# Moving ten expert units of the last mixture beside the second LSTM, summing experts in PSUM, and narrowing the filler matmuls of the recurrent steps

**Profile.** One profiled execution on the slowest core, in us unless ns is written; L12 is line 12 of the kernel. 1 busy time (PEld: TensorE's weight loads), 2 busy tenths in 40 slices (PEclk: granted clock), 3 DMA queues, 4 the chain that ended last, 5 costly groups with the idle time before them and its releaser, 6 DMA issues.

```text
span 1568.1 us, 38236 instructions
## 1 busy us (share of the span) xinstructions
PE 1244.0 (79%) x15842; PEld 900.8 (57%) x15842; DVE 873.1 (56%) x1515; ACT 682.4 (44%) x1428; POOL 144.9 (9%) x152
## 2 busy tenths in 40 slices
PE   8999645898878887247768799197997899979977
PEld 3444213676756767146666688196754666768723
DVE  2212797897866886688771333243332456433378
ACT  3444895433323331036666544253333354435445
POOL 1000000122111212300000000503001000000000
PEclk9999867888867887569889899598998899989889
DMA  1210000011111011523321210112000000000033
GB/s 55 109 48 0 8 12 1 34 36 35 49 48 49 30 43 44 141 50 86 97 78 40 99 48 1 44 43 70 3 0 6 9 14 13 16 7 1 1 139 124
DMA packets 79887, 67.99 MB, mean 43 GB/s; under 512 B 55906, under 2 KB 71266, under 8 KB 75906
## 3 DMA queue, kind: packets, MB, share of 16 engines
q1 hardware_dynamic: 78658, 63.76, 13.3%
q0 software_dynamic: 1088, 2.20, 0.5%
HBM read 45.92 MB, written 20.02 MB: 42 GB/s over the span
## 4 chain that ended last, share of the span: by engine, by line
PE 60%; issue 8%; DVE 7%; ACT 5%; DMA 2%; POOL 1%; ACTq 1%; SPq 0%; DVEq 0%; POOLq 0%
PE banks L794 7%; PE banks L833 5%; PE banks L768 4%; PE banks L1616 4%; PE banks L1611 4%; PE banks L2303 4%; PE banks L2333 3%; PE banks L1621 3%; ACT arena L1505 2%; PE banks L1429 2%; PE banks L2169 2%; PE banks L1411 2%; PE banks L2308 2%; PE banks L2174 2%; PE banks L2342 2%
## 5 line engine op out<-in xcount | busy, mean ns | idle before, releaser
L2370 ACT ACTIVATE arena<-banks 128x512 f32<-128x512 f32 x128 | 76.3, 597 | 119.0 <-PE banks L2333 62.9
L946 DVE SCALAR_TENSOR_TENSOR arena<-banks,qkv_weights,arena 128x496 f32<-128x496 f32 (+2 forms) x192 | 122.6, 707 | 7.6 <-ACT arena L883 7.6
L794 PEld LDWEIGHTS banks<-value_weights_by_tap,arena 128*128 128x128 f32 x1024 | 119.4, 194 | 11.0 <-issue 10.9
L794 PE MATMUL banks<-value_weights_by_tap,arena 128*128 128x128 f32 x1024 | 119.8, 277 | 0.0
L833 PE MATMUL banks<-arena 128*32 128x32 f32 x6144 | 79.7, 218 | 48.4 <-issue 39.0
L303 PE MATMUL banks<-arena 128*128 128x512 f32 x224 | 106.0, 601 | 10.6 <-DVE arena L356 7.0
L295 PE MATMUL banks<-arena 128*128 128x512 f32 x224 | 108.7, 618 | 6.9 <-DMA arena<-in_x 6.9
L833 PEld LDWEIGHTS banks<-arena 128*32 128x32 f32 x6144 | 73.0, 130 | 68.7 <-issue 54.4
L883 ACT ACTIVATE arena<-banks,qkv_weights 128x512 f32<-128x512 f32 x64 | 43.9, 687 | 121.6 <-PE banks L768 121.6
L356 DVE SCALAR_TENSOR_TENSOR arena<-banks,arena 128x512 f32<-128x512 f32 x48 | 34.0, 709 | 93.9 <-PE banks L303 79.8
L335 ACT ACTIVATE arena<-banks,arena 128x512 f32<-128x512 f32 x80 | 54.4, 688 | 64.0 <-PE banks L295 63.8
(11 more groups left out here) (308 smaller groups left out, 2513.3 us busy)
## 6 DMA issues: line engine op xcount, KB each, us to landing
values<-arena SPq DMA_DIRECT2D x8, 1024.0 KB, 5.4
arena<-values SPq DMA_DIRECT2D x8, 1024.0 KB, 6.1
arena<-moe_b_gate SPq DMA_DIRECT2D x8, 1024.0 KB, 4.9
arena<-in_moe_a_w SPq DMA_DIRECT2D x1, 4116.0 KB, 13.1
arena<-mix_gate SPq DMA_DIRECT2D x4, 1024.0 KB, 5.7
arena<-in_mix_w SPq DMA_DIRECT2D x5, 514.5 KB, 3.6
reads<-arena SPq DMA_DIRECT2D x8, 256.0 KB, 2.3
systems<-arena SPq DMA_DIRECT2D x32, 64.0 KB, 2.3
```

The source lines that it names most:

```text
L794: mm = pe.matmul(v_bank(n)[:, j * P:(j + 1) * P], earlier_by[back][:, g * P:(g + 1) * P], tap_v[:, 3 - back, :], start=(back == 0), stop=( ...
L946: dve.scalar_tensor_tensor(out=dst[:, :, back:T], in0=src[:, :, 0:T - back], scalar=tap, in1=dst[:, :, back:T], op0=ALU.mult, op1=ALU.add) ...
L2370: act.activation(dst, bank[u % 2][:, :], ACT.Copy).then_inc(s_ae, 1)
```

**Starting point.**

| what | value |
| --- | --- |
| time, median of 3 runs | 1574.55 us (1574.08 to 1575.14) |
| profiled execution: its own time / span | 1569.87 us / 1568.1 us |
| busy share of the span | TensorE 79%, VectorE 56%, ScalarE 44%, GpSimd 9% |
| granted TensorE clock over the span | 0.868 of full speed |
| granted clock, 910 to 970 us (first LSTM) and 1090 to 1170 us (GRU) | 1.00 |
| granted clock, 1420 to 1480 us (second LSTM) | 1.00 |
| granted clock, 1480 to 1488 us (routing matmuls of the last mixture) | 0.50 |
| last VectorE instruction ends, transfer of the result behind it | 1563.85 us, then 4.2 us to the end of the span |
| GpSimd product of 128x512 float32, elsewhere in the kernel | 1,144 ns |

**Computes.**

```python
# LSTM step (layers 0 and 1)
a = xw_t + prev_h @ Wh
i = sigmoid(a[:, :Hd]); f = sigmoid(a[:, Hd:2*Hd])
o = sigmoid(a[:, 2*Hd:3*Hd]); g = tanh(a[:, 3*Hd:])
next_c = f * prev_c + i * g
next_h = o * tanh(next_c)

# GRU step (layer 1)
Z = sigmoid(xz + H @ Whz.T + bhz); R = sigmoid(xr + H @ Whr.T + bhr)
H_tilda = tanh(xh + R * H @ Whh.T + bhh)
H_new = Z * H + (1.0 - Z) * H_tilda

# last mixture: 8 experts, top 2 for each token
logits = xf @ w_router
top_vals, top_idx = top_k(logits, 2)
probs = softmax(top_vals, axis=-1)
h = square(relu(einsum('nc,ecd->ned', xf, w1)))
y_all = einsum('ned,edc->nec', h, w2)
out = sum(take(y_all, top_idx) * probs[:, :, None], axis=1)

x = x + attn(gru(x, cond))       # layer 1
x = x + last_mixture(lstm(x, cond))
```

**Patch.** The last mixture goes by tiles of 8 time steps. As soon as the second LSTM has finished a tile, that tile's gates are computed inside the following steps (logits and a transpose on TensorE, up to two small VectorE instructions in each step, a sigmoid of a difference in place of softmax). Ten of the 32 units run inside steps 19 to 31: up matmul, relu, and two GpSimd products, then the down matmul one unit later; these steps have no unread matmul. The other 22 units follow the LSTM: relu and square on ScalarE, the product with the gate on VectorE ahead of the down matmul. The eight down matmuls of a tile accumulate in one PSUM bank, and the residual is added once for each tile. Expert weights come in one load. The unread matmul of both LSTMs is 384 columns for steps 0 to 5 and 192 from step 6; in the GRU the first one stays at 256 columns, the second is 128 columns in odd steps and absent in even ones. The old `token_gates`, and in `moe` the strided sum, are removed.

```diff
-        def lstm(use, w_dram, hs, start, work_free, pair_done=None):
+        def lstm(use, w_dram, hs, start, work_free, pair_done=None, beside=None):
...
@@ -1579,6 +1570,8 @@
                                       ALU.add).then_inc(s_c, 1)
                     if pair_done and p == 1 and t > 1:
                         pair_done["vector"](dve, t // 2 - 1)
+                    if beside:
+                        beside["vector"](dve, t)
                     dve.wait_ge(s_so, u + 1)
                     dve.wait_ge(s_tc, u + 1)
                     dve.tensor_tensor(hidden_of(t), sig[p][:, 2 * B:3 * B], tanh_c[p], ALU.mult).then_inc(s_h, 1)
...
@@ -1603,6 +1596,8 @@
                     act.activation(sig[p][:, 2 * B:3 * B], gate_of(O, t), ACT.Sigmoid, bias=bias[:, O:O + 1]).then_inc(s_so, 1)
                     act.wait_ge(s_c, u + 1)
                     act.activation(tanh_c[p], gc[1 - p][:, B:2 * B], ACT.Tanh).then_inc(s_tc, 1)
+                    if beside:
+                        beside["scalar"](act, t)
...
-                def keep_clock():
-                    pe.matmul(bank[7][:, 0:TILE - 2 * B], ident[:, :], residual[:, 0:TILE - 2 * B], start=True, stop=True,
+                def keep_clock(columns):
+                    pe.matmul(bank[7][:, 0:columns].rearrange("p (k n) -> p k n", k=4), ident[:, :],
+                              ones[:, 0:columns // 4].unsqueeze(1).to_broadcast([P, 4, columns // 4]), start=True, stop=True,
                               skip_group_check=True)
                 for semaphore, value in start:
@@ -1637,9 +1633,12 @@
                     hidden(O, t, h, s_go)
                     if q + 1 < T // 2:
                         coming = (F, I) if t % 2 == 0 else (G, O)
-                        keep_clock()
+                        if not (beside and t >= FIRST_TICK):
+                            keep_clock(6 * B if t < 6 else 3 * B)
                         for gate in coming:
                             inputs(gate, q + 1)
+                    if beside:
+                        beside["tensor"](pe, t)
                     if pair_done and t % 2 == 0 and t > 0:
                         pair_done["tensor"](pe, q - 1)
                 if pair_done:
...
+        FIRST_TICK = 19
+        UNIT_TICKS = [t for t in range(FIRST_TICK, T) if t % 8 != 0 and t % 8 != 6]
...
-                def keep_clock():
-                    pe.matmul(bank[7][:, 0:2 * P].rearrange("p (k n) -> p k n", k=2), ident[:, :],
-                              ones[:, :].unsqueeze(1).to_broadcast([P, 2, P]), start=True, stop=True, skip_group_check=True)
+                def keep_clock(k):
+                    pe.matmul(bank[7][:, 0:k * P].rearrange("p (k n) -> p k n", k=k), ident[:, :],
+                              ones[:, :].unsqueeze(1).to_broadcast([P, k, P]), start=True, stop=True, skip_group_check=True)
                 pe.wait_ge(s_yc, ROUTED)
                 pe.wait_ge(s_gru_w, 16)
@@ -2187,13 +2117,14 @@
                     h = cond[:, :] if t == 0 else hidden_of(t - 1)
                     hidden(R, t, h, s_gr)
                     hidden(Z, t, h, s_gz_)
-                    keep_clock()
+                    keep_clock(2)
                     pe.wait_ge(s_rh, t + 1)
                     hidden(H, t, rh[p], s_gh)
                     if more:
                         for gate in ((R, Z) if p == 0 else (H,)):
                             inputs(gate, q + 1)
-                    keep_clock()
+                    if p == 1:
+                        keep_clock(1)
                     if p == 0 and q + 2 < GROUPS:
                         unsort(pe, q + 2)
                 pe.wait_ge(s_h, T)
...
-        s_lb, LB = lstm(1, a["lstm_b_w"], tok(1), [(s_att, TILES)], (s_gru, GRU))
-        load_first_experts(MOE_B, (15, 16), a["moe_b_w"], (s_att, TILES))
-        moe_b_gates, moe_b_transposes = token_gates(tok(1), (s_lb, LB), router_w[:, E8:2 * E8], 2,
-                                  scratch["moe_b_gate"])
-        s_mbx, MB = moe(MOE_B, tok(1), residual, hidden=(11, 12), spread=(13, 14), weights=(15, 16), work=17,
-                        hidden_act="relu2", w_dram=a["moe_b_w"],
-                        spread_src=lambda e: scratch["moe_b_gate"][e].rearrange("g n -> (g n)").partition_broadcast(P),
-                        src_ready=(s_lb, LB), gates_ready=moe_b_gates, prefetched=True,
-                        transpose_gates=moe_b_transposes, by_step=True)
-        finish(residual, s_mbx, MB)
+        states_b = tok(1)
+        experts_b = tok(10).rearrange("p (e w) -> p e w", w=2 * P)
+        rel = [dtile(tok(11), k) for k in range(4)]
+        hid_b = [dtile(tok(16), k) for k in range(4)]
+        spread_b = [arena[:, 12 + 2 * k:14 + 2 * k, :].rearrange("p a n -> p (a n)").rearrange("p (e n) -> p e n", n=TILE)
+                    for k in range(2)]
+        gate_work = tok(17).rearrange("p (k n) -> p k n", n=4 * E8 * E8)
+        (s_w, s_g, s_hb, s_r, s_a, s_y, s_c, s_acc) = mixture_semaphores
+        H0, A0, Y0, C0, ACC0 = MIX.E * 4 * MIX.C, MIX.E * 4 * MIX.C, MIX.E * 4, MIX.E * 4, MIX.E * 4
+        W0, G0 = 16 * MIX.loads(1), [16 * (MIX.loads(k) - (k == 0)) for k in range(2)]
+        UNITS = TILES * E8
+        BESIDE = len(UNIT_TICKS)
+        s_lg = sem("gate_logits_ready_then_gates_transposed")
+        s_st = sem("token_gate_steps")
+        s_gsb = sem("tile_gates_stored")
+        GATE_STEPS = 11
+        def relus(u):
+            return u + 1 if u < BESIDE else BESIDE + 2 * (u - BESIDE) + 2
+        def wait_gated(engine, u):
+            if u < BESIDE:
+                engine.wait_ge(s_c, C0 + 2 * u + 2)
+            else:
+                engine.wait_ge(s_a, A0 + u - BESIDE + 1)
+        def up_bank(u):
+            return bank[6] if u < BESIDE else bank[(u - BESIDE) % 4]
+        def down_bank(n):
+            return bank[(7, 7, 4, 5)[n]]
+        def gate_logits(pe, n):
+            wait(pe, s_r, min(BESIDE, sum(t <= 8 * n + 8 for t in UNIT_TICKS)))
+            for j in range(4):
+                g = 4 * n + j
+                mm = pe.matmul(bank[6][:, j * E8:(j + 1) * E8], states_b[:, g * P:(g + 1) * P], router_w[:, E8:2 * E8],
+                               start=True, stop=True, skip_group_check=True)
+            mm.then_inc(s_lg, 1)
+        def gates_to_rows(pe, n):
+            wait(pe, s_r, min(BESIDE, sum(t <= 8 * n + 14 for t in UNIT_TICKS)))
+            pe.wait_ge(s_st, n * GATE_STEPS + 10)
+            pe.transpose(bank[6][0:4 * E8, 0:P], gate_work[:, 5, 0:4 * E8], ident[:, :]).then_inc(s_lg, 1)
+        def gate_part(dve, n, part):
+            at = n * GATE_STEPS + 2 * part
+            by_token = [P, 4, E8]
+            logits = gate_work[:, 0, 0:4 * E8].rearrange("p (j e) -> p j e", e=E8)
+            more, same = (gate_work[:, k, :].rearrange("p (j e o) -> p j e o", e=E8, o=E8) for k in (1, 2))
+            rank, kept, gap = (gate_work[:, 3, k * 4 * E8:(k + 1) * 4 * E8].rearrange("p (j e) -> p j e", e=E8)
+                               for k in range(3))
+            both = gate_work[:, 4, 0:4]
+            part_of = gate_work[:, 4, 32:32 + 4 * E8].rearrange("p (j e) -> p j e", e=E8)
+            gate = gate_work[:, 5, 0:4 * E8].rearrange("p (e j) -> p j e", j=4)
+            shape = [P, 4, E8, E8]
+            mine, other = logits.unsqueeze(3).to_broadcast(shape), logits.unsqueeze(2).to_broadcast(shape)
+            if part == 0:
+                dve.wait_ge(s_lg, 2 * n + 1)
+                dve.tensor_copy(gate_work[:, 0, 0:4 * E8], bank[6][:, 0:4 * E8]).then_inc(s_st, 1)
+                dve.wait_ge(s_st, at + 1)
+                dve.tensor_tensor(more, other, mine, ALU.is_gt).then_inc(s_st, 1)
...
+            elif part == 5:
+                dve.wait_ge(s_ract, ROUTE_SCALAR + n + 1)
+                dve.scalar_tensor_tensor(out=gate, in0=rank, scalar=1.5, in1=part_of, op0=ALU.is_lt,
+                                         op1=ALU.mult).then_inc(s_st, 1)
+            else:
+                dve.wait_ge(s_lg, 2 * n + 2)
+                wait(dve, s_gsb, 16 * n)
+                dve.tensor_copy(gate_work[0:4 * E8, 5, 4 * E8:4 * E8 + P], bank[6][0:4 * E8, 0:P]).then_inc(s_st, 1)
+        def gate_sigmoid(act, n):
+            act.wait_ge(s_st, n * GATE_STEPS + 9)
+            act.activation(gate_work[:, 4, 32:32 + 4 * E8], gate_work[:, 3, 8 * E8:12 * E8], ACT.Sigmoid).then_inc(s_ract, 1)
...
+        def up_b(pe, u):
+            e, n = u % E8, u // E8
+            if u == 0:
+                pe.wait_ge(s_w[1], W0 + 16)
+            if u < BESIDE:
+                wait(pe, s_r, relus(u - 1) if u else 0)
+                t = UNIT_TICKS[u]
+                pe.wait_ge(s_st, (t - 8) // 8 * GATE_STEPS + 1 if t % 8 < 6 else (t - 14) // 8 * GATE_STEPS + GATE_STEPS)
+            elif u >= BESIDE + 4:
+                pe.wait_ge(s_r, relus(u - 4) - 1)
+            pe.matmul(up_bank(u)[:, :], experts_b[:, e, 0:P], dtile(states_b, n), start=True, stop=True,
```

(136 more changed lines are left out.)

**After the run.** Faster: a run takes 2.2% less time than it did.

The changed kernel takes 1538.76 us (median of 4 runs, 1538.53 to 1543.93) where the kernel before took 1574.85 beside it: a ratio of 0.9777, 95% interval 0.9756 to 0.9799, or 36.1 us less. The profiled execution of before (1569.87 us) was 4.7 us shorter than the median of 1574.55 us, so the two traces differ by 1568.1 - 1536.8 = 31.3 us.

The account below looks back on a forecast made before the run. Bound by the recurrent loop through three engines, then an 88 us serial tail. Tail -38, second LSTM +18, unread columns -8, GRU -5, a little lost to waits: -31 us, so 1544 us, range 1531 to 1560.

Parts of the forecast that it names:

- the filler stands in the queue: Unread columns delay a step about 0.16 us; fewer give about 6 us in the first LSTM, about 5 in the GRU.
- the feared way to 1600 us: Both LSTMs and GRU: clock falls to 0.50, some 0.7 us in 90 steps; units wait on GpSimd; slower, chance 0.07.
- +18 us for ten expert units and the early gates: Second LSTM: lengthened 18 us by ten units at 1.3 us each and about 5 us for logits and VectorE parts.
- -2 for the filler: Second LSTM: halving the unread columns gives 2 us.
- 10 x 1.3 = 13 us: Second LSTM: ten steps with a unit grow from 2.58 to about 3.9 us.
- Gates: Second LSTM: logits of three tiles and the VectorE parts in steps without units add about 5 us.
- 38 us were forecast: Behind the last hidden state: the serial tail falls from 88 us to about 50.
- the forecast had 36 us: Tail: 22 units at 1.72 us of TensorE each, less the two ups done early, take 36 us.
- the last sum and the transfer: End of the tail: one sum of 1.15 us and the transfer of 4.2 us.
- The first down matmul of these units: Start of the tail: logits, ten small VectorE steps, sigmoid, relu and square take about 7 us until it.
- 10 x 1.72 = 17 us: Tail: only 22 of 32 units remain there, each unit wanting about 1.72 us of TensorE.
- TensorE's queue sets those steps: Second LSTM steps with units: a unit queues 1.72 us on TensorE in place of 0.64 us of unread columns.

**Why the forecast held, and which of its terms did not.**

The forecast was 1544 us, from 1531 to 1560, and faster; it is 1538.76. Direction and range held. The sum of -31 us is close to the 36.1 measured, and partly by luck: in the traces the tail and the second LSTM together came out 7 us worse than forecast, and the attention, which the sum left out, gave 6.1 us.

**The main cause.** Two parts of the change share the gain. The narrower fillers (the unread matmuls of the recurrent steps), put alone into the kernel before, make 0.9875 of its time (0.9857 to 0.9892), about 20 us; the new last mixture with the old fillers makes 0.9905 (0.9891 to 0.9919), about 15 us. Their product is 0.9781, and the whole change measured 0.9777. In the mixture, the gain is the reordering behind the LSTM, not the units inside it: with all 32 units behind the LSTM the ratio is 0.9752 (0.9737 to 0.9768).

**Right: the filler stands in the queue.** The forecast was 6 us in the first LSTM and 5 in the GRU, because an unread matmul delays the next step's gates. They became 5.6 and 5.5 us shorter, and as long as before when the old fillers were put back. Behind an even step of the GRU the next gates now start 0.10 us behind the state in place of 0.53. The granted clock stayed at 0.98 and 1.00 there, so the feared way to 1600 us, a clock at half in all three recurrences at 0.7 us a step, did not come about; where the second LSTM did run at half clock, a step with 384 unread columns took 3.85 us in place of 2.58, so 1.27 more.

**Missed: the attention.** The attention between the GRU and the second LSTM has the same code in all kernels, and the forecast gave it no term. It took 230.9 and 230.3 us behind the old fillers and 221.6 to 225.7 in the six traces with the narrow ones, at a granted clock of 0.90 or 0.91 against 0.92 to 0.94. With the narrow fillers alone it took 225.3 us, so the gain comes with them. How they reach into the attention stays open: that a shorter GRU moves it against the falls of the clock would fit, but no run tried it separately.

**Mis-sized: the second LSTM.** The forecast was +18 us for ten expert units and the early gates inside it and -2 for the filler, 16 in all; it grew by 20.0. Units were put at 10 x 1.3 = 13 us and cost 15.8 against the kernel without them, part of it in steps at half clock: the step after the first of two steps without filler or unit took 6.14 us. Gates cost 4.4 us (5 forecast): in the kernel without units, for each of three tiles, three steps take 3.24, 2.74 and 2.73 us in place of 2.42. Without units, 24 steps with the narrow filler save 0.16 us each, 3.9 in all, but four steps at the start of the changed kernel's LSTM ran at half clock for 3.85 us each, 3.7 us more than before, which ate that. The code of these steps does not decide it: of the eight traces, all with 384 unread columns in these steps, four show the four slow steps, one of them with the old fillers.

**Mis-sized: the tail.** 38 us were forecast and 35.1 came. For the 22 units behind the LSTM the forecast had 36 us and they took 37.45; the last sum and the transfer took 5.4 us, as forecast. The first down matmul of these units came 10.2 us behind the last state in place of 7: the last unit of the LSTM put its two matmuls ahead of the routing, and TensorE was at a clock of 0.50 in both halves of that stretch:

```profile
1483.80:1488.00 4.20, 4.20 (x10) 2.08 (x9) 0.00 (x0) 0.60 (x1) 1.69 (x2) 0.50 0.63 250
1488.00:1492.30 4.30, 4.30 (x9) 2.23 (x9) 2.99 (x10) 0.46 (x2) 0.83 (x1) 0.50 0.58 248
```

**Wrong in effect: ten units inside the LSTM.** The terms had them save 10 x 1.72 = 17 us behind the LSTM for 13 us in it. They saved 14.1 (67.2 us of tail without them, 53.1 with them) and cost 15.8. TensorE's queue sets those steps, as the forecast says: with the GpSimd products left out a steady step was 3.63 us against 3.68. But the products hold the state back nearly as long, by a way that the forecast did not have: beside them VectorE's cell sum took 1.18 us in place of 0.22. And TensorE is what sets the tail too, so a unit moved from one queue of TensorE to another saves only what idle time it fills there. In the kernel without units there was little: TensorE shows 79.0 us busy in the LSTM's 82.2.

**Where the reordering gains.** Before, VectorE's first product with a gate came 23.45 us behind the last state, because it waited for the gates of all tokens and their trip through DRAM; with early gates and no units in the LSTM it came 6.43 us behind. Closing each expert by itself and summing on VectorE, as before, cost 3.4 us of tail. So of the 21.0 us that the tail lost without any moved unit, about 17 lie ahead of the first product and 3.4 are the sum in PSUM. That the 17 are the early gates is read from the timelines; no run put only the gates back.

**What to carry to other kernels.**

Before counting work moved beside a recurrence as saved, look at which engine sets the pace at both ends: here TensorE set both, and ten moved units gained nothing that could be told apart. An unread matmul that holds the clock is itself in the queue of the next step: compare the time from state to first result with that of a step that has no filler, and narrow it down to that. Undo each part of a change alone: here the smallest edit, the filler, was worth about 20 us and the largest about 15.

**What the runs showed of the hardware.**

A GpSimd product on two SBUF tensors stops VectorE's sum of two SBUF tensors until it ends: the 64-column cell sum took 1.18 us in place of 0.22 beside a product of 1.27 us, starting 0.18 us behind its start and ending 0.09 us behind its end, and 0.22 to 0.23 again when the products were left out, while ScalarE's 64-column activations kept 0.31 us. The Trainium skill, page "SBUF — State Buffer", section "SBUF: two separate sides", says that of a GpSimd instruction that reads SBUF and a VectorE instruction with two SBUF inputs, whichever starts first has their shared port pair for the whole instruction, and that "the other fully blocks"; the trace agrees, with these 1.18 us.

The granted clock can stay low under a filler that holds it elsewhere. Steps with 384 unread columns ran at 3.85 us four times in a row at the start of the second LSTM, in a stretch at 0.54 of full speed, where the kernel before had one such step with the same columns, and steps with 192 columns stayed at 0.57 for 20.5 us in one kernel and at 1.00 in another with the same code there. A filler that is wide enough in one trace is not shown to be so in the next.
